# A megakernel of attention and mixture of experts on eight cores: more weight conversions beside the attention, and all of the shared expert's among them

## The edit

Conversions start at eight steps of a pair (l = 2, 7, 12, ... 37) in the first seven pairs, and at four steps (2, 12, 22, 32) in the last one: 60 in place of 32. All 16 pieces of the shared expert are converted, in place of 5, so there are 80 conversions in all in place of 69, and 20 in place of 37 are left for the shared blocks. The loads of the shared expert wait for the 16 shared conversions alone (a semaphore of their own), and all 16 read bf16 copies.

```diff
-CONV_S = (11, 12, 13, 14, 15)
+CONV_S = tuple(range(16))
...
-    cv_done = sem("cv_done")
+    cvs_done = sem("cvs_done")
+    cve_done = sem("cve_done")
...
-                pool.dma_start(out=dst[c0:c0 + 128, :], in_=src[r0:r0 + 128, :]).then_inc(cv_done, 16)
+                pool.dma_start(out=dst[c0:c0 + 128, :], in_=src[r0:r0 + 128, :]).then_inc(cvs_done if e == 0 else cve_done, 16)
...
             if n in CONV_S:
-                pool.wait_ge(cv_done, 16 * len(CONV_S))
+                pool.wait_ge(cvs_done, 16 * len(CONV_S))
...
-            if s < NSTEP and l in (2, 10, 20, 30):
+            if s < NSTEP and l % 5 == 2 and (j < 7 or l % 10 == 2):
                 convert(1)
...
         convert(len(conv_seq))
-        pool.wait_ge(cv_done, 16 * len(conv_seq))
+        pool.wait_ge(cve_done, 16 * 8 * NCV)
```

## The computation

```python
x = layernorm(x + attention(x))          # 16 heads of 64, causal, rotary; x is 2048 x 1024 a core
x = layernorm(x + ffn(x))

def ffn(x):                              # C = 1024, I = 4096, E = 8, K = 2
    logits = relu(x @ Wr1 + br1) @ Wr2 + br2
    tg, ti = top_k(softmax(logits), 2); tg = softmax(tg / 2)
    out = silu(x @ Ws1 + bs1) @ Ws2 + bs2            # shared expert, every token
    for e in range(8):
        h = silu(x @ We1[e] + be1[e]) @ We2[e] + be2[e]
        out = out + sum(tg * (ti == e))[:, None] * h
    return out
```

## Where the time went without the edit

| what | us |
|---|---|
| median of 3 runs | 3015.63 (3010.22 to 3028.95) |
| the profiled execution | 3006.25 |
| its span on the slowest core, core 7 | 3004.6 |
| spans of the other cores | 2923.5 to 2990.1 |
| TensorE busy | 2413.5 (80%) |
| second tile of shared block 1 stored (issue on SyncE's queue) | 914.99 |
| of block 2 | 1002.01 |
| of block 3 | 1124.15 |
| of block 4 | 1177.12 |
| of block 5 | 1235.29 |
| issue of the last of the first 18 conversions of the shared blocks (GpSimd, group starting at 867.56) | 869.0 |
| last conversion issued | 1217.48 |

### Its profile

How to read it: one execution, slowest core, us unless ns; L and a number is a source line. 1 busy time by engine, 2 the same in 40 slices (tenths; PEclk the granted TensorE clock), 3 DMA queues, 4 the chain that set the end, 5 groups by cost and what they waited for, 6 DMA issues and landing times.

```text
span 3004.6 us, 42790 instructions; the slowest of 8 cores (2923.5 to 3004.6 us)
## 1 busy us (share of the span) xinstructions
PE 2413.5 (80%) x16148; PEld 1432.4 (48%) x16148; DVE 530.7 (18%) x798; ACT 853.7 (28%) x1382; POOL 882.9 (29%) x970
## 2 busy tenths in 40 slices
PE   4999999757957619983787999899799989999950
PEld 3333332224535406652555666666566656665630
DVE  1455455431100000010000000000000000000026
ACT  2566666323311102220111222222122222222212
POOL 3444444441030000002222333333233333333226
PEclk9999999888988859997988999999899999999975
DMA  9555444677999995519992018429901838111257
GB/s 165 71 85 85 71 71 80 152 169 154 177 123 92 100 134 75 94 51 228 227 228 88 29 29 174 136 63 225 247 29 29 227 97 239 29 29 36 68 179 251
DMA packets 109492, 363.27 MB, mean 121 GB/s; under 512 B 52304, under 2 KB 52688, under 8 KB 88144
## 3 DMA queue, kind: packets, MB, share of 16 engines
q0 software_dynamic: 78048, 277.93, 50.3%
q1 hardware_dynamic: 31248, 82.61, 8.3%
HBM read 848.44 MB, written 125.87 MB: 324 GB/s over the span
## 4 chain that ended last, share of the span: by engine, by line
PE 69%; another core or an unknown queue 10%; DMA 9%; issue 4%; DVE 3%; POOL 3%; ACT 1%; SPq 0%; DVEq 0%; POOLq 0%; ACTq 0%; PEldq 0%
PE pS L1013 26%; PE pP L993 17%; PE pC L993 9%; DMA xrow<-x2bd,tls 4%; PE pP L847 4%; PE pC L937 3%; PE pS L913 2%; DMA xb<-x 2%; PE pP L824 2%; PE pM L941 2%; DMA wsl<-w2r 1%; PE pP L883 1%; DMA b1s<-b1r 1%; PE pS L919 1%
## 5 line engine op out<-in xcount | busy, mean ns | idle before, releaser
L1013 PE MATMUL pS<-wsl,hb 128*128 128x512 bf16 x3968 | 922.3, 388 | 135.7 <-DVE yev L1312 132.1
L993 PE MATMUL pP<-xT,wsl 128*128 128x256 bf16 x5296 | 666.8, 278 | 92.3 <-ACT hb L1140 46.3
L1013 PEld LDWEIGHTS pS<-wsl,hb 128*128 128x128 bf16 x3968 | 397.0, 100 | 583.2 <-issue 176.9
L993 PEld LDWEIGHTS pP<-xT,wsl 128*128 128x128 bf16 x5296 | 521.9, 99 | 195.0 <-issue 109.2
L1140 ACT ACTIVATE hb<-pP,b1e 128x256 bf16<-128x256 f32 x491 | 231.2, 474 | 802.8 <-PE pP L993 723.6
L993 PE MATMUL pC<-xT,wsl 128*128 128x256 bf16 x2640 | 350.9, 277 | 40.4 <-ACT hb L1140 26.7
L1111 ACT ACTIVATE et<-pS,cst 128x1024 bf16<-128x1024 f32 (+1 forms) x320 | 314.4, 986 | 238.7 <-PE pS L913 132.9
L750 POOL DMA_INDIRECT wsl<-cve,iwc x184 | 181.8, 988 | 592.2 <-PE pP L993 308.5
L993 PEld LDWEIGHTS pC<-xT,wsl 128*128 128x128 bf16 x2640 | 259.7, 99 | 91.8 <-issue 49.1
L750 POOL DMA_INDIRECT wsl<-w2r,iw x161 | 159.1, 988 | 408.1 <-PE pS L1013 387.4
L1140 ACT ACTIVATE hb<-pC,b1e 128x256 bf16<-128x256 f32 x245 | 116.2, 474 | 405.1 <-PE pC L993 353.1
(11 more groups left out here) (149 smaller groups left out, 1395.4 us busy)
## 6 DMA issues: line engine op xcount, KB each, us to landing
cve<-w1r POOLq DMA_DIRECT2D x56, 1024.0 KB, 24.6
ysd<-yev SPq DMA_DIRECT2D x46, 512.0 KB
cve<-w2r POOLq DMA_DIRECT2D x8, 1024.0 KB, 37.6
xb<-x SPq DMA_DIRECT2D x16, 512.0 KB, 6.2
x2d<-x2f SPq DMA_DIRECT2D x16, 512.0 KB, 4.2
x2row<-x2d SPq DMA_DIRECT2D x16, 512.0 KB, 48.2
based<-yev SPq DMA_DIRECT2D x16, 512.0 KB
bt<-based SPq DMA_DIRECT2D x16, 512.0 KB, 5.0
```

Of the source, the lines that this page charges most:

```text
L993: mm = pe.matmul(ring[q % 3][:, 0:256], w[:, c * 1024 + k * 128:c * 1024 + k * 128 + 128], xT[:, k * S + col0:k * S + col0 + 256], start=( ...
L1013: mm = pe.matmul(pS[t][:, nn * 512:nn * 512 + 512], h[:, kc * 256 + t * 128:kc * 256 + t * 128 + 128], w[:, kc * 1024 + nn * 512:kc * 1024 ...
```

## Forecast, written ahead of the run

The prediction took the kernel to be bound by DMA in the shared blocks: 3015 us, less 95 us gained there, plus 15 us charged for the attention, gives 2935 us, with 2880 to 2985 us as the range.

## On the chip

New time over old: 1.0102, so slower.

The changed kernel is slower. Over 22 runs of each on several occasions its median is 3037.97 us, and that of the kernel before 3005.23 us; the ratio is 1.0102, with a 95% interval of 1.0076 to 1.0127. (Now and then all cores of a die run some per cent longer at a lower clock, whatever the kernel; the ratios leave such executions out, the medians don't.) The profiled execution took 3036.76 us, its span on the slowest core, now core 5, 3035.2 us.

The account below looks back on a forecast made before the run.

Parts of the forecast that it names:

- the shared blocks were bound by DMA: Shared blocks: DMA share 0.98, TensorE busy 16.67 of 50 us; fewer conversions and half-size loads gain time there.
- 65 in blocks 2 and 3: Shared blocks 2 and 3: they lose 97 us before the change, of which 65 us was expected back.
- 25 at block 1: Shared block 1: some 48 us lost there before the change, of which 25 us was expected back.
- 5 around the first loads: Around the first loads of the shared blocks: 5 us expected back.
- the charge of 15 us for the attention: Attention: a full queue delays the xb loads at the last pair; 15 us added to the time.
- a backlog of some tens of microseconds: Attention's last pair: the full queue was expected to run that far behind and delay the xb loads.
- 6 us: Attention: low estimate for one piece; with 8.7 us as the high one, eight cost 48 to 70 of 60.6 us.
- The way to the other side that the prediction named: Attention: DMA over 60 us behind, weights and xb late each pair; 120 us lost, 3040 us; slower by over 1%: 0.05.
- 3015 us: Whole kernel: the time before the change from which the prediction took its gain and added its charge.

## Review

### Why the prediction was wrong

The main cause of the outcome: eight conversions a pair ask the DMA for more than it serves, the queue falls behind (its conversions land 103 to 113 us after their issue in the last three pairs, where the median before was 10.8), and the attention, which had waited for almost no DMA, starts to wait for it. That put the eviction of the first tile of the shared expert 114 us later (779.1 to 893.1 us, means over the cores), against 77 us gained in the shared blocks. With six conversions a pair, the fourteen others left for the shared blocks, the first tile came at 769.1 us, and the kernel was faster than before (ratio 0.9933, interval 0.9895 to 0.9972) instead of slower (1.0102, interval 1.0076 to 1.0127).

- **That the shared blocks were bound by DMA and would gain was right; where they would gain was partly wrong.** I had forecast 95 us: 65 in blocks 2 and 3, 25 at block 1, 5 around the first loads. The stretch from the first to the last shared tile shrank from 557.8 to 480.9 us, by 77. Blocks 2 and 3 gave 79 us (203.2 to 124.5), nearly all in block 3. The 25 us at block 1 did not come: it took 129.2 us before and 128.5 after. The first 18 conversions that start in the shared blocks were as thick as before, and VectorE still waits 53.6 us at block 1 for a row tile x2row; from block 3 on only two were left. In the changed kernel with only five shared pieces converted, where 9 conversions were left for the shared blocks in place of 20, block 1 took 93.5 us.

- **The step that failed is the charge of 15 us for the attention.** I had said that the queue would run full, with a backlog of some tens of microseconds. The right price stood nearly in the trace before, 120 GB/s in the saturated stretch, 8.7 us a piece; I set it beside 6 us, got from a DMA share of 0.42 with five pieces in 75 us, and charged as if the truth lay near the lower one. Under load the kernel after moved 112 to 113 GB/s over most of the attention. A piece of 1.049 MB takes 9.3 us at 113 GB/s, eight take 74 us, the pair's 0.52 MB of weights another 4.6 us: 79 us in a pair of 60.6 us. So each pair adds 18 us to the backlog. The trace shows it: the first conversion of a pair landed 59.0, 76.8 and 95.1 us after its issue in three pairs in a row. From there TensorE's waits for weights, 33 to 39 us in all, stretched the pairs, and the delay grew more slowly, to 112.8 us at the last pair. With the 120 GB/s of before the same sum gives 74 us a pair, 14 too many, and some 96 over seven pairs, so the trace before already spoke against a charge of 15.

- **What the backlog costs had been underpriced too.** It comes out in two waits: 33 to 39 us over the cores for weights of queries and keys, and 88 to 90 us for the normalised context, where 12 to 15 had been. The second isn't a transfer that TensorE reads. GpSimd has to add the output bias to three tiles of x first. It waits for them in order (they landed about 37, 68 and 98 us after their issue), and only then writes the context. With no conversions started in the seventh pair that wait was 22 to 28 us and the first tile came 68 us earlier; 49 of the 68 were given back later, since those eight conversions moved into the shared blocks. Putting these additions behind the writing of the context left TensorE waiting for VectorE's evictions instead, 75 to 81 us, and gained nothing (first tile at 891.1 us).

- **The way to the other side that the prediction named is what happened, nearly to the number.** It was that the attention's DMA falls behind, the attention loses 120 us against 95 gained, and the time is 3040 us. Measured: 114 against 77, and 3038 us. That the time came out so near was partly luck: it was built on 3015 us and a gain of 95, and 3005 and 77 were measured. The weights came late in two or three waits a core and the x tiles only in the last pair, not both in each pair. It was given a chance of 0.05, too little for a backlog that had only been guessed.

- **The eleven added pieces seem to be a second, smaller cost, which the prediction left out.** It counted the pieces taken out of the shared blocks, not the work added in total. With only five shared pieces converted and eight a pair, the first tile was as late as ever (908.8 us), so they didn't cause the attention's loss. The last shared tile came at 1350.7 us, 23 us earlier than in the changed kernel as a mean over the cores of one execution each. On core 5, the slowest of both, it came 6 us later (1375.7 and 1369.7 us), and the ratios, 1.0056 and 1.0102, have overlapping intervals, so a saving in time isn't shown. With all sixteen and four a pair the shared blocks took 52 us more than before in the one execution that can be compared.

The Trainium skill, page "HBM Reference", section "Specifications (TRN2)", says that with both cores of a domain streaming each gets about 358 GB/s. This case's trace comes near it. A conversion reads 2 MB for each MB that it writes, and conversions are 8.4 of the 8.9 MB of a pair, so 113 GB/s are about 326 GB/s with the reads, an estimate from the sizes.

How the x tiles fared beside the full queue is shown by their landings 30 us apart: 512 KB in 30 us is 17 GB/s, of 119 GB/s in that stretch. They landed at 599.0, 629.4 and 660.3 us, and the last conversion issued before them at 660.9 us. The Trainium skill, page "DMA: Bandwidth & Descriptors", section "Queues, rings and completion order", says that a DMA engine takes turns between the queues it has work for, a packet at a time. The landings agree in so far as the first two tiles, on SyncE's queue, overtook the backlog of GpSimd's queue, while getting a small part of the rate; the third came with its end. No run here shows the turns themselves.

What stays open is how the 88 us divide between GpSimd's order and the lateness of the rows. No kernel was run in which each addition stood just ahead of its use.

### What to carry to other kernels

Price work that is to be hidden behind another stage at the rate of a stretch where the DMA is saturated on all cores, multiply it by the number of pieces in one period of that stage, and compare it with the period; what is over adds up from period to period. Then ask what lands last when the queue is that long: here it was three small loads on another queue at the end of the attention, and an engine that works in order had to wait for it ahead of something that TensorE needed. Where the demand stayed just inside the served rate the same hiding was free here: with six pieces a pair TensorE had its full 71 of 75 us.

### What the hardware showed that was not expected

The DMA's busy share doesn't tell how much room is left. In the attention before, 68 GB/s went with a share of 0.42, by which 162 GB/s would fit at a full share; with eight conversions a pair the share was 1.0 at 113 GB/s, 1.66 times the traffic for 2.4 times the share. At six a pair it read 0.80 at 106 GB/s and 0.97 at 112 GB/s. So a byte kept the DMA engines busy for longer at the higher rates; whether the memory or something on the way to it is the reason was not tried.
